# Attention over 32 images: value sums one step earlier, and two more moves of each group on ScalarE's queue

## The edit

Two constants. The value sums of a group, and with them the scaling and the output (`OUT_LAG` follows `PV_LAG`), come one step earlier. ScalarE's queue also issues blocks 1 and 3 of slab 3, in step 8, and SyncE's queue leaves them out. No buffer and no arithmetic changes.

```diff
 SLAB_LAG = 7
-PV_LAG = SLAB_LAG + GROUP + 1
+PV_LAG = SLAB_LAG + GROUP
 TURN_INVERSES_LAG, WRITE_INVERSES_LAG = 5, 6
 OUT_LAG = PV_LAG + GROUP
...
 PROBS = 2
-ACT_MOVES_LAG, ACT_MOVES_SLABS, ACT_MOVES = 5, 3, (1, 3)
+ACT_MOVES_LAG, ACT_MOVES_SLABS, ACT_MOVES = 5, 4, (1, 3)
```

## What the kernel has to compute

```python
B, C, H, W = x.shape                       # 32, 128, 32, 32, float32
mean = jnp.mean(x, axis=(0, 2, 3), keepdims=True)
var = jnp.var(x, axis=(0, 2, 3), keepdims=True)
t = (x - mean) * jax.lax.rsqrt(var + EPS)
t = t * gamma[None, :, None, None] + beta[None, :, None, None]
t = t.reshape(B, C, H * W).transpose(0, 2, 1)
q, k, v = jnp.split(t @ W_kqv.T + b_kqv, 3, axis=-1)
s = jnp.einsum('bnc,bmc->bnm', q, k) / scale
o = jnp.einsum('bnm,bmc->bnc', jax.nn.softmax(s, axis=-1), v)
o = o @ W_proj.T + b_proj
return o.transpose(0, 2, 1).reshape(B, C, H, W) + x
```

## Where the time went without the edit

| | |
|---|---|
| median of 3 runs | 873.42 us |
| profiled execution | 873.45 us, span 871.6 us |
| PE busy | 819.8 us (94%) |
| DVE busy | 795.0 us (91%) |
| ACT busy | 681.0 us (78%) |
| POOL busy | 682.8 us (78%) |
| DMA share of 390 to 490 us | 0.88 |
| granted TensorE clock | 1.00 |
| DVE row maximum, turn of a tile | 1209 ns, 1222 ns |
| moves, issue to landing, median | SPq 3.3 us, ACTq 3.4 us |

### Its profile

How to read it: one execution, slowest core, us unless ns; L and a number is a source line. 1 busy time by engine, 2 the same in 40 slices (tenths; PEclk the granted TensorE clock), 3 DMA queues, 4 the chain that set the end, 5 groups by cost and what they waited for, 6 DMA issues and landing times.

```text
span 871.6 us, 14427 instructions
## 1 busy us (share of the span) xinstructions
PE 819.8 (94%) x3886; PEld 684.2 (79%) x3886; DVE 795.0 (91%) x964; ACT 681.0 (78%) x978; POOL 682.8 (78%) x326
## 2 busy tenths in 40 slices
PE   1087999999999999999999999999999999999998
PEld 1075888888888888888888888888888878888877
DVE  5779999999999999999999999999999999999974
ACT  4558878888887788888877888888788878888882
POOL 1106888898888888888888888888888978888882
PEclk9999999999999999999999999999999999999999
DMA  9918788988888889888888998898889988888791
GB/s 364 410 58 218 196 230 234 252 230 219 235 225 234 228 234 255 226 218 238 223 233 228 241 248 223 225 236 223 229 233 249 234 215 231 223 210 207 215 236 68
DMA packets 80044, 199.05 MB, mean 228 GB/s; under 512 B 27125, under 2 KB 27642, under 8 KB 79994
## 3 DMA queue, kind: packets, MB, share of 16 engines
q1 hardware_dynamic: 61020, 148.41, 58.5%
q10 hardware_dynamic: 18974, 50.11, 26.2%
HBM read 48.50 MB, written 17.83 MB: 76 GB/s over the span
## 4 chain that ended last, share of the span: by engine, by line
PE 89%; DMA 5%; DVE 2%; ACT 2%; issue 1%; ACTq 0%; SPq 0%; DVEq 0%
PE value_sums L915 38%; PE scores L891 13%; PE scores L892 13%; PE scores L893 13%; PE projected L871 6%; DMA turned<-in_x 4%; DMA pt_low<-turned 2%; PE projected L864 2%; PE projected L862 2%; PE projected L863 2%; DVE neg_max L696 1%; PE scores L850 1%; ACT probs L438 1%; DVE turned L708 1%; ACT probs L441 0%
## 5 line engine op out<-in xcount | busy, mean ns | idle before, releaser
L398 POOL TENSOR_TENSOR pt_low<-pt_low,pt_high 128x1024 fp32r<-128x1024 f32 x252 | 604.5, 2407 | 155.8 <-ACT pt_high L525 154.2
L696 DVE TENSOR_REDUCE neg_max<-scores 128x1 f32<-128x1024 f32 x256 | 309.5, 1209 | 40.3 <-PE scores L893 39.4
L573 ACT ACTIVATE probs<-scores,neg_max 128x1024 f32<-128x1024 f32 x254 | 283.5, 1116 | 78.7 <-DVE neg_max L696 74.7
L525 ACT CAST pt_high<-pt_low 128x1024 fp32r<-128x1024 f32 x252 | 264.4, 1049 | 73.9 <-DMA pt_low<-turned 46.2
L708 DVE STREAM_TRANSPOSE turned<-probs 128x1024 f32<-128x1024 f32 x252 | 308.0, 1222 | 0.0
L891 PE MATMUL scores<-x_high,y_high 128*128 128x512 f32 x512 | 206.3, 403 | 7.6 <-ACT probs L573 5.9
L892 PE MATMUL scores<-x_low,y_high 128*128 128x512 f32 x512 | 200.4, 391 | 0.0
L893 PE MATMUL scores<-x_high,y_low 128*128 128x512 f32 x512 | 199.5, 390 | 0.0
L915 PE MATMUL value_sums<-pt_high,v_high 128*128 128x512 f32 x504 | 134.9, 389 | 0.0
L915 PE MATMUL value_sums<-pt_low,v_high 128*128 128x512 f32 x504 | 134.7, 389 | 0.0
L915 PE MATMUL value_sums<-pt_high,v_low 128*128 128x512 f32 x504 | 134.6, 389 | 0.0
(11 more groups left out here) (134 smaller groups left out, 503.5 us busy)
## 6 DMA issues: line engine op xcount, KB each, us to landing
pt_low<-turned SPq DMA_DIRECT2D x630, 128.0 KB, 3.3
pt_low<-turned ACTq DMA_DIRECT2D x378, 128.0 KB, 3.4
x_in<-in_x SPq DMA_DIRECT2D x32, 512.0 KB, 5.2
inv_rows<-inverses SPq DMA_DIRECT2D x63, 256.0 KB, 4.1
out_dram<-x_in SPq DMA_DIRECT2D x31, 512.0 KB, 4.1
turned<-in_x SPq DMA_DIRECT2D x28, 512.0 KB, 7.6
inverses<-inv_blocks SPq DMA_DIRECT2D x63, 16.0 KB
out_dram<-x_in SPq DMA_DIRECT2D x2, 256.0 KB, 2.0
```

Source lines behind the costliest of these rows:

```text
L398: nc.gpsimd.tensor_tensor(slab(pt_low[:, slot, a]), raw_slab(slot, a), slab(pt_high[:, buf, a]).bitcast(F32), ALU.subtract).then_inc(pt_lo ...
L525: nc.scalar.copy(pt_high[:, buf, a].rearrange("p m i -> p (m i)"), raw_slab(slot, a)).then_inc(pt_high_ready, 1)
L573: nc.scalar.activation(prob, scores[j % 2][:, :], ACT.Exp, bias=neg_max[:, s:s + 1], scale=1.0, accum_out=row_sum[:, s:s + 1]).then_inc(ex ...
L696: nc.vector.tensor_reduce(neg_max[:, j % SMALL:j % SMALL + 1], scores[j % 2][:, :], axis=AX.X, op=ALU.max, negate=True).then_inc(max_ready, 1)
```

## A guess before measuring

TensorE bounds the kernel before at 12.51 us a group; VectorE, with its wait, was to bound it after at 13.3. The 0.8 us more, times 61, gives 49 us on 873.4; taking a little less, 917 us, range 888 to 942.

## On the chip

Slower: a run takes 0.98% more time than it did.

The changed kernel takes 882.01 us (median of 5 runs, 880.13 to 884.04) against 873.42 before (872.25 to 873.78); the ratio is 1.0098, 95% interval 1.0086 to 1.011. The profiled execution took 884.04 us, span 882.2 us, 10.6 us more than the span of before.

The account below looks back on a forecast made before the run.

Parts of the forecast that it names:

- the late moves of the fourth slab: ScalarE's two step 8 moves read the buffer tile 8's turn fills; the cast waiting for them starts 4.6 us after its maximum.
- VectorE stands still 1.5 us in every group: Before VectorE's turn: moves land about 4.5 us after the row maximum, the turn could start after 3.0, so 1.5 us idle.
- the wait adds to VectorE's cycle beyond its spare 0.67 us, times 61: VectorE's cycle grows from 11.84 to 13.3 us against 12.51 a group, 0.8 us more, times 61 groups = 49 us.
- the shorter lag of the value sums is free and brings at most 1.6 us: 1.4 us of value matmuls per group move one step earlier, adding nothing; filling idle time at start and end gains 1.6 us.
- The strongest case for the other side: Moves land about when VectorE arrives, its 0.67 us spare absorbs the rest: 871.8 us; faster 0.04, within 0.2% 0.05.

## Review

### Why the prediction was right in direction and wrong in size

The forecast was 917 us, range 888 to 942; the kernel took 882.01. It got slower mainly because VectorE's turns (its transposes of the exponentials) now wait for two DMA moves that are issued late: with these moves alone it took 883.36 us against 873.97.

- **That the late moves of the fourth slab (slab 3, as slabs count from 0) hold VectorE's turn of the next tile into the same buffer: right, and it is the main cause.** With only the two moves given to ScalarE's queue in step 8 (the eighth tile after the group's first), and the value sums where they were, the kernel took 883.36 us, 1.15% more than before. With six moves on that queue as before, but slab 3's among them in place of slab 0's, it took 886.32 us, 1.47% more: it is not the number of issues but the late slab. VectorE's idle time before its turns went from 0.0 to 36.3 us in the changed kernel, 32.1 of it for moves out of the buffer that the turn fills.
- **That VectorE stands still 1.5 us in every group: wrong, the term that was mis-sized.** It is 36.3 us over 62 groups, 0.6 us each. I took the landing of slab 3's moves from that of slab 0's, 4.3 to 4.6 us behind the row maximum. At 417.34 the buffer was free 3.26 us after the maximum, 2.0 us after the end of the second issue, where slab 0's pair had taken 3.1 us from its end in the kernel before (415.24 to 418.35). This is so all through the loop: between 240 and 690 us of the changed kernel the median from the end of the second issue to the last landing is 2.0 us for slab 3's pairs, 3.3, 3.5 and 2.9 us for those of slabs 0 to 2. Why is not shown. Slab 0's go out in the midst of SyncE's own burst of six moves and slab 3's between two bursts; but with the two moves alone slab 2's pairs, too, had hardly a move of SyncE's queue issued around them, and took 3.3 us all the same. Besides, at 414.18 the first move went out while ScalarE still worked on an earlier cast, 0.5 us before the exponential that stands ahead of it in the program ran. The Trainium skill, "DMA: Bandwidth & Descriptors", section "Anatomy of one DMA", gives some 2.0 us of fixed time for a DMA on GpSimd's path. In these traces the fastest of the moves, on the other two queues, lands 2.2 us after its issue; the second one of slab 3, issued at 414.73, let the turn start after 2.6 us, so it was little hindered.
- **That the wait adds to VectorE's cycle beyond its spare 0.67 us, times 61: wrong with it, though the limit held.** With waits of 0.6 us the cycle is 11.84 + 0.6 = 12.44 us, under TensorE's 12.51. In the trace with the two moves alone, with waits of 0.5 us a group, the row maxima from tile 56 to 208 lost no time against before; with slab 3's among six moves the waits there were 0.7 us a group, and 4.2 us were lost. Where it fitted, the wait only took the place of the one for TensorE's scores (40.3 us of idle time before the row maxima became 9.2).
- **Where the loss comes from instead: the largest piece is one long wait.** The spare absorbs 0.6 us but not the exceptions. In the profiled executions the changed kernel loses 12.1 us against the one before from the first tile to the last, 4.8 of them within sixteen tiles. There the turn at 750.40 waited 4.37 us, as ScalarE's queue issued the moves 1.9 us late, in the code behind the loop, and they landed late as well; between tiles 208 and 224 the kernel fell back from 3.8 to 8.6 us behind the one before. Right behind that turn stand a wait of TensorE of 2.88 us (at 755.89) and 3.4 us at half its granted clock. With the moves alone the same place has a wait of 4.45 us, and one of 3.04 us stands at 207.35, behind a late landing and not a late issue. Between tiles 56 and 208 the changed kernel lost 2.7 us, where the one with the moves alone lost nothing and the one with the value sums a step earlier alone lost 2.1: that part most likely goes with the value sums' shorter lag, next point. Before the change slab 3's moves had been issued by 408, 3 us before the exponential of step 8 at 410.85, and some lateness there cost nothing: ScalarE paused behind the loop in that kernel too (1.48 us before the exponential at 710.77, put down to issuing as well), and no turn waited.
- **That the shorter lag of the value sums is free and brings at most 1.6 us: half right.** With it alone the kernel took 876.13 us, 0.22% slower. I had looked at the value sums and their casts and had missed that scaling and output move along, into the step in which VectorE makes the low part of y, an input of the scores: 4.41 us between two row maxima, once a group. With scaling and output put back into their old step, and six moves, it took 872.76 us, 1.1 us less than the kernel before. The gain has about the foreseen size, but it stands at one end and not at both: in both traces with the early value sums and six moves the stretch behind the last row maximum is 1.3 to 1.4 us shorter than before, while up to tile 208 the one with the old output step neither gained nor lost more than 0.1 us after tile 0.
- **The strongest case for the other side**, that VectorE's spare absorbs the landings, was worked out to 871.8 us. Its mechanism is what the loop mostly showed; it failed on the exceptions and on the crowding. I had given a faster kernel a chance of 0.04 and one within 0.2% 0.05, which was too little for a mechanism that held in most groups. By the typical wait alone the kernel would have lost nothing in the loop, so that the direction came out right is in part luck.

What stays open: why ScalarE's queue pauses behind the loop. The trace calls it "issue", and no run here takes it apart. From 743 to 747 us, around the pause, the list of DMA queues (packets, MB, share of the 16 engines) has a row of the kind "instruction":

```profile
q14 instruction: 2, 0.02, 2.0%
```

The kernel before has three such packets from 705 to 712 us, around its own pause at 710.77. So the loading of code is a candidate, but this is a coincidence in time and not a cause shown. Open too are the 2.7 us that the changed kernel loses from tile 224 to the last, and each microsecond of the first 56 tiles, in which the single traces differ most.

### What to carry to other kernels

A landing time is to be read at the place where the move will stand, or given as a range: pairs of moves of the same size took 3.1 us from the end of their issue in one step and 2.0 us in another. A wait is first held against the spare time of its engine, and then against its own worst cases, since the mean may fit while single ones of 3 to 4 us do not; a buffer's last reader should stand early enough for those. And when a constant shifts one engine's work, list all steps that hang on it: here the scaling and output went along and met other work in their new step.

### What the runs showed of the hardware

- Issues on ScalarE's queue were cheap by twos and dear by threes. Two take 1.2 us, which mostly hides behind the exponential of 1.1 us. With three in two of the steps the kernel took 910.17 us (4.0% more), with four in one 905.37 us (3.5%). With four, casts waited 71.5 us in all for the issuing (103 waits, the longest 2.0 us), with three 56.1 us (62 waits), beside 18.3 us (59 waits) in the kernel before; later landings and stretches at the granted clock of 0.50 are in these times too.
- The same kind of move landed at different speed in different steps: in the loop of the changed kernel pairs of 128 KB moves on ScalarE's queue landed, in the median, 2.0 us after the end of their issue in step 8 and 2.9 to 3.5 us after it in steps 5 to 7.
- Moving two of sixteen moves from one queue to the other changed no bandwidth: 231 GB/s in the middle stretch after, 232 before, DMA share 0.88 in both. The Trainium skill, "DMA: Bandwidth & Descriptors", section "Issuing engines are not separate DMA queues", says that DMAs of all issuing engines run on the same 16 DMA engines. The unchanged rate fits that.
- Behind the wait of 2.88 us on TensorE at 755.89 in the changed kernel, matmuls of 512 columns stood 0.42 us apart for some 3 us in place of 0.23, and the granted clock from 756.65 to 760.06 was 0.50, the lower of the two levels (1.2 and 2.4 GHz). The eight matmuls from 756.66 on took some 1.6 us longer for it.
